# Two of twelve looked-up tables are gathered instead, and the first unit's one-hots come ahead of its subtractions

### Which function is being tuned?

```python
e = jnp.stack([tbl_0[ids[:, 0]], ..., tbl_25[ids[:, 25]]], axis=1)      # 512 x 26 x 128
combined = jnp.concatenate([dense[:, None, :], e], axis=1)              # 512 x 27 x 128
z = jnp.einsum('bfd,bgd->bfg', combined, combined)[:, iu, ju]           # upper triangle, 351 pairs
h = jnp.concatenate([z, dense], axis=1)                                 # 512 x 479
h = jnp.maximum(h @ W_top1 + b_top1, 0.0)                               # 479 x 512
h = jnp.maximum(h @ W_top2 + b_top2, 0.0)                               # 512 x 256
y = h @ W_top3                                                          # 256 x 1
```

### Which lines change?

Tables 24 and 25 leave the list of looked-up tables, so that there are ten units and not twelve, and 16 gathered tables and not 14. Each tile's last group has four tables and not two, except in tile 3, where the last four are two groups of two. The groups are spread anew behind the units, and group 6 now comes ahead of `gram(0)`. In the first unit VectorE makes all four one-hots ahead of the two subtractions. The integer copy of the first ids now shares its memory with the output row; this makes room for the larger `rows`.

```diff
--- before.py
+++ after.py
@@ -15,7 +15,7 @@
 
 
 
-MATMUL_TABLES = [1, 8, 14, 17, 18, 19, 20, 21, 22, 23, 24, 25]
+MATMUL_TABLES = [1, 8, 14, 17, 18, 19, 20, 21, 22, 23]
 LOOKUPS = len(MATMUL_TABLES)
 GATHER_TABLES = [f for f in range(TABLES) if f not in MATMUL_TABLES]
 GATHERS = len(GATHER_TABLES)
@@ -30,7 +30,7 @@
 UNITS = 2 * PAIRS
 
 
-DVE_CHUNKS = [4, 3, 4, 3, 4, 3, 4, 3, 4, 3, 4, 3]
+DVE_CHUNKS = [4, 3, 4, 3, 4, 3, 4, 3, 4, 3]
 DVE_BEFORE = [sum(DVE_CHUNKS[:u]) for u in range(UNITS + 1)]
 ACT_BEFORE = [HALF_CHUNKS * u - DVE_BEFORE[u] for u in range(UNITS + 1)]
 RING = 4
@@ -55,9 +55,10 @@
               + [f + 1 for f in GATHER_TABLES[GROUP:]])
 
 
-TURNS = [(0, 0, 4), (0, 4, 8), (0, 8, 12), (0, 12, 14), (1, 0, 4), (1, 4, 8), (1, 8, 12), (1, 12, 14), (2, 0, 4), (2, 4, 8), (2, 8, 12), (2, 12, 14), (3, 0, 4), (3, 4, 8), (3, 8, 12), (3, 12, 14)]
+TURNS = [(t, first, first + GROUP) for t in range(TILES) for first in range(0, GATHERS, GROUP)]
+TURNS[-1:] = [(TILES - 1, GATHERS - GROUP, GATHERS - 2), (TILES - 1, GATHERS - 2, GATHERS)]
 TURNS_UP_TO = [sum(1 for turn in TURNS if turn[0] <= t) for t in range(TILES)]
-TURNED_BEHIND = [[], [], [0], [1], [], [2], [3], [], [4], [], [], [5]]
+TURNED_BEHIND = [[], [], [0], [1], [2], [3], [4], [5], [], [6]]
 
 
 WARM_UPS = [2, 3, 10]
@@ -112,7 +113,6 @@
         one = sb("one", [P, 1])
         scratch = sb("scratch", [P, 1])
         distance = sb("distance", [P, SIDE, BATCH])
-        first_ids_i = sb("first_ids_i", [SPREAD, BATCH], i32)
         first_ids = sb("first_ids", [SPREAD, BATCH], fp32r)
         pick = sb("pick", [SPREAD, SPREAD], fp32r)
         ids_sb = [sb(f"ids_sb{n}", [P, SIDE, BATCH]) for n in range(IDS_RING)]
@@ -127,7 +127,8 @@
         b2_sb = sb("b2_sb", [P, CHUNKS2])
         hid1 = sb("hid1", [P, CHUNKS1, P])
         hid2 = sb("hid2", [P, CHUNKS2, P])
-        y_sb = sb("y_sb", [1, BATCH])
+        y_sb = sb("y_sb", [SPREAD, BATCH])
+        first_ids_i = y_sb.bitcast(i32)
 
         turn_ps = [ps(f"turn_ps{n}", [P, GROUP, P]) for n in range(2)]
         gram_ps = ps("gram_ps", [P, LANE, STEP])
@@ -222,7 +223,7 @@
             sp.dma_start(b2_sb[:, :], b2).then_inc(small_in, 16)
             sp.dma_start(w2_sb[:, :, :], w2).then_inc(w2_in, 16)
             sp.wait_ge(y_out, TILES)
-            sp.dma_start(out, y_sb[:, :]).then_inc(stored, 16)
+            sp.dma_start(out, y_sb[0:1, :]).then_inc(stored, 16)
             sp.wait_ge(stored, 16)
 
         @block.gpsimd
@@ -402,9 +403,8 @@
                     turn(k)
             gram(0)
             look_up_rest(LOOKUPS - 2)
-            turn(6)
+            turn(7)
             look_up_rest(LOOKUPS - 1)
-            turn(7)
             for s in range(SLOTS + 1):
                 pe.wait_ge(w1_in[s], 16)
             pe.wait_ge(w2_in, 16)
@@ -440,6 +440,7 @@
             for k in range(CHUNKS1):
                 layer2(2, k)
             turn(15)
+            turn(16)
             layer3(2)
             gram(3)
 
@@ -514,8 +515,9 @@
                     dve.wait_ge(first_half_done, m)
                 elif m >= 1:
                     dve.wait_ge(lookup_done, SIDE * m)
+                between = HALF_CHUNKS if u == 0 else 2
                 for b in range(SIDE):
-                    for c in (range(2), range(2, DVE_CHUNKS[u]))[b]:
+                    for c in range(DVE_CHUNKS[u])[:between] if b == 0 else range(DVE_CHUNKS[u])[between:]:
                         nc.vector.tensor_scalar(onehot[u % 2][:, c, :, 0:samples(SIDE * m)], ids_of(u, 0, samples(SIDE * m)),
                                                 row_id[:, h * HALF_CHUNKS + c:h * HALF_CHUNKS + c + 1],
                                                 None, ALU.is_equal).then_inc(onehot_set_v, 1)
@@ -564,8 +566,8 @@
             rest_onehot(UNITS - 2)
             rest_onehot(UNITS - 1)
             repeat(1)
+            turned_out(6)
             pairs_out(0)
-            turned_out(6)
             first_turned_out(8)
             pairs_out(1)
             relu2(0)
@@ -574,6 +576,7 @@
             relu2(1)
             first_turned_out(12)
             turned_out(14)
+            turned_out(16)
             relu2(2)
             pairs_out(3)
 
@@ -636,7 +639,7 @@
                 for k in TURNED_BEHIND[u - 2] if u >= 2 else []:
                     if k % 2 == 1:
                         turned_out(k)
-                if u == 9:
+                if u == UNITS - 3:
                     act.wait_ge(dense_in, 16)
                     for slot in (DENSE_SLOT, AGAIN + DENSE_SLOT):
                         last = nc.scalar.copy(feat[:, :, slot, :], dense_rows[:, :].rearrange("p (m j) -> p m j", j=BLOCK))
@@ -665,7 +668,7 @@
 
             def result_out(t):
                 act.wait_ge(y_done, t + 1)
-                nc.scalar.copy(y_sb[:, bass.ts(t, P)], y_ps).then_inc(y_out, 1)
+                nc.scalar.copy(y_sb[0:1, bass.ts(t, P)], y_ps).then_inc(y_out, 1)
 
             def last_result_out(t):
                 for c in range(CHUNKS2):
@@ -673,7 +676,7 @@
                     nc.scalar.activation(hid2[:, c, :].rearrange("p (a b) -> p a b", b=STEP), last_hid2_ps[c], ACT.Relu,
                                          bias=b2_sb[:, c:c + 1]).then_inc(hid2_out, 1)
                 act.wait_ge(y_done, t + 1)
-                nc.scalar.copy(y_sb[:, bass.ts(t, P)].rearrange("p (a b) -> p a b", b=STEP), last_y_ps).then_inc(y_out, 1)
+                nc.scalar.copy(y_sb[0:1, bass.ts(t, P)].rearrange("p (a b) -> p a b", b=STEP), last_y_ps).then_inc(y_out, 1)
 
             pairs_of(0, 2)
             rest_result(LOOKUPS - 2)
```

### What did one profiled run look like?

The page is one execution under the profiler, slowest core; times in us unless marked ns, Lnnn a source line. Parts: engine busy times, 40 slices in busy tenths (PEclk is TensorE's granted clock), DMA queues, the critical chain, the costliest instruction groups (busy, mean ns, idle before and its releaser), DMA issues.

```text
span 114.3 us, 2683 instructions
## 1 busy us (share of the span) xinstructions
PE 105.9 (93%) x1064; PEld 92.4 (81%) x1064; DVE 73.4 (64%) x162; ACT 63.7 (56%) x149; POOL 57.6 (50%) x63
## 2 busy tenths in 40 slices
PE   4979999999999998997999999989998998995992
PEld 3637788888888886887999999969997996994990
DVE  3599599999898997989459614960099213059000
ACT  5583339659769589494159414863088431058222
POOL 2777777777776877777777777660000000000000
PEclk9999999999999999999999999999999999999999
DMA  2999997998968992378121121120000000000000
GB/s 79 283 282 381 371 356 224 312 318 266 300 149 296 324 318 64 77 211 228 49 67 46 46 72 49 46 60 14 6 0 0 0 6 0 0 6 0 0 0 1
DMA packets 7713, 15.17 MB, mean 133 GB/s; under 512 B 2067, under 2 KB 2067, under 8 KB 7702
## 3 DMA queue, kind: packets, MB, share of 16 engines
q1 hardware_dynamic: 5766, 11.29, 29.9%
q0 software_dynamic: 1792, 3.67, 11.8%
q10 hardware_dynamic: 144, 0.05, 0.2%
HBM read 15.00 MB, written 0.00 MB: 131 GB/s over the span
## 4 chain that ended last, share of the span: by engine, by line
PE 72%; DVE 15%; ACT 7%; issue 3%; POOL 1%; DVEq 0%; POOLq 0%
PE gram_ps L264 32%; PE gram_ps L322 14%; DVE pairs L475 12%; PE hid_ps L334 8%; PE hid_ps L290 4%; PE turn_ps L302 3%; ACT parts L601 2%; PE hid_ps L329 2%; PE turn_ps L334 2%; ACT onehot L618 2%; PE hid_ps L356 2%; PE hid_ps L366 2%; DVE hid L544 1%; ACT distance L615 1%; DVE onehot L519 1%
## 5 line engine op out<-in xcount | busy, mean ns | idle before, releaser
L240 POOL DMA_INDIRECT rows<-tbl,index x56 | 56.8, 1014 | 18.0 <-issue 16.8
L264 PE MATMUL gram_ps<-onehot,parts 128*128 128x512 f32 (+1 forms) x192 | 45.7, 394 | 1.6 <-ACT onehot L618 0.7
L264 PEld LDWEIGHTS gram_ps<-onehot,parts 128*128 128x128 f32 x192 | 35.1, 196 | 10.3 <-DVE onehot L519 2.0
L519 DVE TENSOR_SCALAR onehot<-ids_sb,row_id 128x1024 fp32r<-128x1024 int32 (+2 forms) x42 | 28.6, 717 | 2.6 <-PE gram_ps L264 1.8
L475 DVE COPY pairs<-gram_ps 32x128 f32<-32x128 f32 (+1 forms) x64 | 18.1, 282 | 19.0 <-PE gram_ps L322 18.0
L475 ACT COPY pairs<-gram_ps 32x128 f32<-32x128 f32 (+1 forms) x64 | 16.5, 258 | 15.6 <-PE gram_ps L322 14.6
L523 DVE TENSOR_TENSOR parts<-table_sb,parts 128x512 fp32r<-128x512 f32 x24 | 16.3, 680 | 1.1 <-ACT parts L601 1.1
L322 PEld LDWEIGHTS gram_ps<-feat 128*64 128x64 f32 x512 | 15.7, 138 | 0.9 <-issue 0.6
L322 PE MATMUL gram_ps<-feat 128*64 128x54 f32 x512 | 16.2, 222 | 0.2 <-issue 0.2
L601 ACT CAST parts<-table_sb 128x512 fp32r<-128x512 f32 x24 | 13.8, 619 | 4.3 <-PE gram_ps L264 3.8
L334 PE MATMUL hid_ps<-pairs,w_sb 128*128 128x128 f32 x112 | 14.7, 276 | 0.1
(11 more groups left out here) (43 smaller groups left out, 57.1 us busy)
## 6 DMA issues: line engine op xcount, KB each, us to landing
table_sb<-padded SPq DMA_DIRECT2D x24, 256.0 KB, 4.9
ids_sb<-ids_rows SPq DMA_DIRECT2D x5, 512.0 KB, 4.4
w_sb<-w SPq DMA_DIRECT2D x5, 256.0 KB, 3.3
rows<-tbl,index POOLq DMA_INDIRECT x56, 3.9
w_sb<-w SPq DMA_DIRECT2D x1, 512.0 KB, 5.0
dense_rows<-dense_t SPq DMA_DIRECT2D x1, 256.0 KB, 5.9
dense_sb<-dense_pair_columns SPq DMA_DIRECT2D x1, 256.0 KB, 5.4
index<-ids ACTq DMA_DIRECT2D x1, 52.0 KB, 1.8
```

Of the source, the lines that this page charges most:

```text
L240: pool.indirect_dma_start(rows[:, t, n, :], None, tables[f], bass.IndirectOffsetOnAxis(ap=index[:, t, f:f + 1], axis=0),).then_inc(gathere ...
L264: last = nc.tensor.matmul(lookup_bank(n), parts[u % 2][:, part, b, c * DIM:(c + 1) * DIM], onehot[u % 2][:, c, b, 0:samples(n)].rearrange( ...
L519: nc.vector.tensor_scalar(onehot[u % 2][:, c, :, 0:samples(SIDE * m)], ids_of(u, 0, samples(SIDE * m)), row_id[:, h * HALF_CHUNKS + c:h * ...
```

### How long did it take before?

| | before |
|---|---|
| median time of 3 runs | 117.07 us |
| time of the profiled execution | 116.45 us |
| its span | 114.3 us |
| PE (TensorE matmul) busy | 105.9 us, 93% |
| DVE (VectorE) busy | 73.4 us, 64% |
| ACT (ScalarE) busy | 63.7 us, 56% |
| POOL (GpSimd) busy | 57.6 us, 50% |
| gathers, issue to landing, median | 3.9 us |
| granted TensorE clock, all 40 slices | 0.9 or more |

### What was predicted before the run?

TensorE was taken to set the pace during the lookups. The terms -7.3 - 0.6 + 0.9 + 0.3 - 0.2 + 0.4 gave about -6.5 us, taken as -6.3 for the gathers: 110.8 us, 8 in 10 between 110.0 and 112.0 us.

### What happened to the run time?

Faster: a run takes 6.1% less time than it did.

The changed kernel takes 109.84 us, the median of 4 runs between 109.04 and 110.56 us. Against 117.03 us for the kernel before this is a ratio of 0.9388, 95% interval 0.9305 to 0.9471: faster by some 7 us. In six more runs in a later set the median was 109.67 us, ratio 0.9387 (0.9343 to 0.9431). The forecast was 110.8 us, with 110.0 to 112.0 us as the range: the direction and nearly all of the size are right, and the time lies 0.16 us under the range.

What follows compares the result with a forecast made beforehand.

Steps and rivals of the forecast that it cites:

- one pair of lookup units less on TensorE: Lookup stretch, 7.67 to 40.4 us: taking out two tables removes 32 matmuls, all on the path, for -7.3 us.
- The eight added turns and ScalarE's queue: Eight more tables turned on TensorE, +0.9 us; larger groups load ScalarE ahead of its one-hots of units 7 and 9, +0.3 us.
- The step back behind gram(0): Group 6 moves ahead of gram(0) at no net cost; perhaps 0.2 us comes back behind gram(0).
- The split at the end of tile 2: VectorE copies group 16 ahead of its relu, between the last layer-2 matmul and layer 3: about +0.4 us.
- The first unit's order: First unit: the third one-hot no longer waits behind a 0.68 us subtraction, bringing TensorE's stream forward by about 0.6 us.
- The gathers: End of tile 2: last gather lands at 88.4 to 89.4 us, just in time or up to half a microsecond late.

### Why was the prediction right in its cause and missed its range?

**The main cause: one pair of lookup units less on TensorE.** The kernel went from 117.03 to 109.84 us because TensorE, which sets the pace while the tables are looked up, has 32 lookup matmuls less. The forecast took 7.3 us off the path for the 32 matmuls of the removed pair. That held. Between the first turn and the first pair products the kernel takes 27.26 us after the change and 33.76 us before. Issuing 32 matmuls twice in the changed kernel, with all other engines as they were, put 7.26 us back into this stage, with 0.6 us more in the stage behind it, and brought the time to 117.34 us, against 116.84 us for the kernel before in the same set. The rival, that the gain comes from less work for VectorE and ScalarE and from fewer bytes, is ruled out by that run: with their work as light as in the changed kernel the gain was gone.

**The eight added turns and ScalarE's queue.** Turning eight more gathered tables was put at 0.9 us on TensorE, and the waits for a ScalarE that has larger groups to copy at 0.3 us. Ahead of the first pair products six more tables are turned, 0.66 us, and -7.31 + 0.66 leaves 0.15 us of new waits to make the measured -6.50 us. The stage from the pair products of tile 1 to those of tile 2 grew by 0.23 us, two turns.

**The step back behind gram(0).** The forecast expected 0.2 us back from moving a group of turns ahead of gram(0), the pair products of tile 0. From gram(0) to gram(1) the kernel takes 11.76 us, and took 11.75 us: in the changed kernel the chain goes through ScalarE's copies of the pairs there, so TensorE's turns no longer set the end of this stage.

**The split at the end of tile 2.** The last four gathered tables of tile 3 are turned in two groups of two, and VectorE copies the second group ahead of its relu for tile 2; this was put at 0.4 us for the copy, in addition to the turns. The stage from gram(2) to gram(3) grew by 0.70 us, and with the last four tables in one group it was back at its old length, 18.35 us. The mechanism was right and the cost larger: the relu now waits for the four turns (0.45 us) and for the copy behind them, together 0.7 us, where without the split it starts as soon as the second layer is done.

**The first unit's order: the step that failed, as a mis-sized term.** In the first unit all four one-hots now come ahead of the subtractions. The forecast gave this 0.6 us, the length of the subtraction that was ahead of the third one-hot. With the new order alone the kernel before went from 116.54 to 115.56 us, ratio 0.9919 (0.9882 to 0.9956), 0.95 us; with the old order put back the changed kernel took 110.91 us against 109.67 us, by the ratios 0.96 us. Both figures lie above 0.6 us, though the interval of the first, 0.51 to 1.38 us, still holds it. Two effects lie in it. The third one-hot lets TensorE start 0.55 us earlier, but lookup matmuls start 0.43 us apart at that point and 0.23 us apart later, and in two traces in which this spacing halves at about 11.9 us (one before the change, one after) only 0.34 us of the 0.55 us is left at the first turn. The rest would be the moment of the halving itself: it lies between 10.0 and 11.9 us in the five traces with the new order, at 11.9 and 13.4 us in the two with the old one. The ranges touch, and two traces of the changed kernel alone are 2 us apart. With the old order and TensorE kept at unused work ahead of the third lookup matmul, this matmul started 1.65 us later, and the kernel still took only 110.37 us. That TensorE's idle time of 0.47 us in the first unit delays its faster level is what the traces point to; it is supported and not proven. The Trainium skill, "TensorE: Matmul & The Clock Gate", section "What's actually happening", states that the number of slow matmuls at a kernel's start varies from run to run; two traces of the changed kernel agree, with the halving 2 us apart and everything behind it 0.9 us apart.

**The gathers: a cost that did not come.** The forecast made its sum of -6.5 us smaller by 0.2 us, because the last gather might land at 88.4 to 89.4 us, as TensorE needs it. It was issued earlier, at 84.76 us, and the transfers ended by 87.0 us (timeline of GpSimd, then stretches of the changed kernel, all engines: PE, PEld, DVE, ACT and POOL busy, clock, DMA share, GB/s), while the last four tables are turned from 89.15 us on:

```profile
84.76 0.94 POOL L241 DMA_INDIRECT rows<-tbl,index  x1 [0.30 <-issue]
```

```profile
86.50:87.00 0.50, 0.50 (x7) 0.50 (x7) 0.00 (x0) 0.04 (x1) 0.00 (x0) 1.00 0.23 66
87.00:87.50 0.50, 0.50 (x7) 0.50 (x6) 0.10 (x1) 0.33 (x1) 0.00 (x0) 1.00 0.00 0
```

**What had no term.** The time of a run beyond its span was 2.09 to 2.20 us in every run with twelve looked-up tables and 1.76 to 1.88 us in every run with ten, also in the kernel with doubled matmuls: 0.3 us that no row of the span shows and that the forecast had no term for. Which part of the change it comes from stays open.

**The sum by what was measured.** Stages behind turn 0: -6.50 + 0.0 + 0.23 + 0.70 + 0.0 = -5.57 us. First unit: -0.95 us. Beyond the span: -0.32 us. Together -6.84 us; the ratio 0.9387 to 116.84 us means -7.16 us, and its interval, -6.65 to -7.68 us, holds the sum; some 0.3 us stays unexplained. Against this sum the forecast's -6.3 us missed 0.35 us of the first unit, 0.3 us beyond the span and 0.2 us for gathers that weren't late; the stages behind turn 0 went the other way, -5.57 us where it had -5.9 us, mostly the 0.2 us that did not come back behind gram(0). So errors in both directions met, and the miss of the range would have been larger without the 0.33 us that went the other way. The low end of the range was only 0.8 us away, while single runs of the changed kernel spread over 1.5 us, and two traces of it differ by 0.9 us in the start alone.

### What carries over to other kernels?

Where one engine's stream is unbroken in the chain, count on work taken off it to come off the end (here 32 matmuls of 7.31 us took 6.50 us off their stage, with 0.66 us of turns added), and double just that work to test that it is this engine. An idle gap in TensorE's first microseconds may cost more than its length (here the order that removes 0.47 us of it was worth 0.95 us), because the matmuls around it run at half the rate and the faster rate may come later. Compare two traces stage by stage from a common event, and check where the matmul spacing halves in each before trusting the difference of their starts.

### What did the runs show of the hardware?

- The granted clock of the profile reads 1.00 from the start, while lookup matmuls of 512 columns start 0.43 us apart up to a moment between 10.0 and 13.4 us and 0.23 us apart afterwards. 512 columns at 1.2 GHz are 0.427 us and at 2.4 GHz 0.213 us; here the spacing of the matmuls, and not this column, tells the level.
- Two runs of the changed kernel with the halving at 11.9 and 10.0 us ended 0.93 us apart, with all later stages equal to 0.02 us. The runs spread over 1.6 us before the change (116.02 to 117.59 us, 38 runs) and 1.5 us after it (109.04 to 110.56 us, 10 runs).
- GpSimd issued the late gathers every 1.25 us, with an idle time of 0.30 us behind each, and no bytes moved from 87.0 to 87.5 us, 1.3 us after the last issue ended; the chain of the changed kernel has no wait for one of them.
- The time of a run beyond its span was 0.3 us less in all kernels with ten looked-up tables, 117.34 us long or 109.36 us, than in those with twelve. So it doesn't go with the length of the kernel or its lookup matmuls. These kernels also share the rest of the change, such as the memory of the output row, and what the 0.3 us consist of was not tried.
